# Moving rests, key sums and residual sums of a decoder layer from VectorE to GpSimd

**Trace summary.** The page is one execution under the profiler, slowest core; times in us unless marked ns, Lnnn a source line. Parts: engine busy times, 40 slices in busy tenths (PEclk is TensorE's granted clock), DMA queues, the critical chain, the costliest instruction groups (busy, mean ns, idle before and its releaser), DMA issues. The chain is left out here.

```text
span 1753.7 us, 34517 instructions
## 1 busy us (share of the span) xinstructions
PE 1594.2 (91%) x13452; PEld 1399.0 (80%) x13452; DVE 1264.4 (72%) x2838; ACT 955.0 (54%) x1788; POOL 603.8 (34%) x855
## 2 busy tenths in 40 slices
PE   6999999999997899379999999999999999999964
PEld 4766766767666788269999999999999999999843
DVE  7677767676673777367777777787777877777587
ACT  3565655655653344146556566666665566656442
POOL 2001000110101222154665455744666455743110
PEclk8999999999998999679999999999999999999986
DMA  6534545435320011211010000001010010000000
GB/s 161 144 98 93 136 123 116 95 98 128 76 58 1 1 73 73 94 51 31 20 32 19 26 32 20 32 13 32 20 32 31 14 32 20 32 1 1 1 3 9
DMA packets 32689, 90.90 MB, mean 52 GB/s; under 512 B 8552, under 2 KB 17424, under 8 KB 32528
## 3 DMA queue, kind: packets, MB, share of 16 engines
q1 hardware_dynamic: 32528, 88.71, 19.1%
HBM read 40.43 MB, written 8.91 MB: 28 GB/s over the span
## 5 line engine op out<-in xcount | busy, mean ns | idle before, releaser
L389 DVE TENSOR_TENSOR c_p_lo<-c_turn_ps,c_p_hi 128x512 fp32r<-128x512 f32 x384 | 264.3, 688 | 170.3 <-ACT c_p_hi L338 167.2
L338 ACT ACTIVATE c_p_hi<-c_turn_ps 128x512 fp32r<-128x512 f32 x384 | 228.4, 595 | 233.7 <-PE c_turn_ps L246 232.5
L1027 DVE TENSOR_REDUCE a_chunk_max<-a_side_ps 128x1 f32<-128x512 f32 (+1 forms) x416 | 260.8, 665 | 96.0 <-PE a_side_ps L778 95.7
L356 ACT ACTIVATE c_prob<-c_score_ps,c_neg_max 128x836 f32<-128x836 f32 (+1 forms) x256 | 245.3, 958 | 41.3 <-DVE c_neg_max L427 39.5
L2353 PE MATMUL c_pv_ps<-c_p_hi,c_v_lo 128*128 128x256 f32 (+1 forms) x896 | 261.1, 291 | 0.0
L380 DVE TENSOR_REDUCE c_chunk_max<-c_score_ps 128x1 f32<-128x836 f32 (+2 forms) x384 | 257.1, 721 | 4.7 <-PE c_score_ps L276 4.7
L246 PE MATMUL c_turn_ps<-consts,c_prob 128*128 128x128 f32 (+1 forms) x1792 | 246.9, 275 | 11.5 <-DVE c_p_lo L389 11.3
L2354 PE MATMUL c_pv_ps<-c_p_hi,c_v_hi 128*128 128x256 f32 (+1 forms) x896 | 250.3, 279 | 0.0
L2355 PE MATMUL c_pv_ps<-c_p_lo,c_v_hi 128*128 128x256 f32 (+1 forms) x896 | 250.1, 279 | 0.0
L938 ACT ACTIVATE a_prob<-a_st_ps 128x1024 f32<-128x1024 f32 (+1 forms) x224 | 214.1, 959 | 53.5 <-PE a_st_ps L762 52.8
L246 PEld LDWEIGHTS c_turn_ps<-consts,c_prob 128*128 128x128 f32 (+1 forms) x1792 | 206.3, 140 | 33.4 <-DVE c_p_lo L389 18.7
(11 more groups left out here) (337 smaller groups left out, 2804.7 us busy)
## 6 DMA issues: line engine op xcount, KB each, us to landing
a_stack<-a_k_hi SPq DMA_DIRECT2D x128, 200.1 KB, 4.2
a_stack<-a_k_lo SPq DMA_DIRECT2D x64, 200.1 KB, 4.2
a_ctx<-in_ctx_dram SPq DMA_DIRECT2D x16, 768.0 KB
c_ctx<-in_ctx_dram SPq DMA_DIRECT2D x16, 768.0 KB
absorbed_queries<-b_q_out SPq DMA_DIRECT2D x16, 512.0 KB, 3.3
c_q_raw<-absorbed_queries SPq DMA_DIRECT2D x16, 512.0 KB, 3.3
w<-in_L_ffn_w_dram SPq DMA_DIRECT2D x2, 512.0 KB
fold_raw<-in_L_xattn_Wkv_dram SPq DMA_DIRECT2D x2, 512.0 KB
```

Source lines behind the costliest of these rows:

```text
L338: last = nc.scalar.activation(p_hi[u][:, 4 * c:4 * c + 4, P * j:P * j + P], turn_ps[c % 2][:].rearrange("p (t q) -> p t q", t=4), ACT.Copy)
L356: nc.scalar.activation(prob[s % 2][:, probs_of[c]], score_ps[:, cols], ACT.Exp, bias=neg_max[:, s % 2:s % 2 + 1], accum_out=sums[:, (s // ...
L389: last = nc.vector.tensor_tensor(p_lo[u][part], turn_ps[c % 2][:].rearrange("p (t q) -> p t q", t=4), p_hi[u][part].bitcast(F32), ALU.subt ...
L1027: nc.vector.reduce_max(out, rows, AX_X).then_inc(side_taken, 1)
```

**Timings so far.**

| | us |
|---|---|
| median of 3 runs | 1756.41 (1752.18 to 1757.27) |
| the profiled execution | 1755.67 |
| its span | 1753.7 |
| VectorE busy, whole span | 1264.4 (72%) |
| GpSimd busy, whole span | 603.8 (34%) |
| first work of `rest_of_layer_1` | at 1668.11 |
| residual sums of the mixing layer, groups 0 to 3 | at 1682.18, 1697.91, 1714.05, 1730.44 |

**Reference program.**

```python
# L1_attn: weighted sums over past keys, and the present key with its own factor
k = jnp.exp(jnp.minimum(xm @ Wk.T, K_CLAMP))
kv = k * v
wkv   = jnp.einsum('htu,buhd->bthd', Wm, kvh).reshape(B, T, H * D)
sum_k = jnp.einsum('htu,buhd->bthd', Wm, kh).reshape(B, T, H * D) + K_EPS
rwkv = jax.nn.sigmoid(r) * wkv / sum_k
# L1_ffn: rounding to 256ths, a GELU of straight lines between 33 points, rounding
h = float2fix(jnp.einsum('bsd,df->bsf', x, w1) + b1, 8)
h = pwlin_gelu_basic(h, 8, 8)      # value at the floor in quarters, plus slope times the rest
out = jnp.einsum('bsf,fd->bsd', h, w2) + b2
return float2fix(out, 8)
...
x = x + _L1_attn_ref(_layernorm(x), ...)
x = x + _L1_ffn_ref(_layernorm(x), ...)
```

**Modification.** GpSimd takes three kinds of work from VectorE. The sum of present and past keys (`present_keys`) and the residual sum of the outputs (`sums`, all groups but the last) are moved as they are. The rest of the floor was one operation of two steps on VectorE; on GpSimd it is two operations (`rests`) with a semaphore between them.

```diff
+            def present_keys(n):
+                pool.wait_ge(s.past_done, n + 1)
+                pool.wait_ge(s.k_first, n + 1)
+                nc.gpsimd.tensor_tensor(low[n][:], k_first[n][:], past[n][:, SEQS:2 * SEQS, 0:SEQ], ALU.add).then_inc(s.low_done, 1)
+
+            def rests(n, i):
+                blocks = slice(2 * i, 2 * i + 2)
+                pool.wait_ge(s.left_done, 2 * n + i + 1)
+                nc.gpsimd.tensor_scalar(rest[n][:, blocks], left[n][:, blocks], TO_QUARTER, None, ALU.subtract).then_inc(s.floored, 1)
+                pool.wait_ge(s.floored, 2 * n + i + 1)
+                nc.gpsimd.tensor_tensor(rest[n][:, blocks], rest[n][:, blocks], h[n][:, blocks], ALU.subtract).then_inc(s.rest_done, 1)
+
+            def sums(n):
+                pool.wait_ge(s.o_rounded, n + 1)
+                nc.gpsimd.tensor_tensor(x6[n][:], x6[n][:], x5[n][:], ALU.add).then_inc(s.out_done, 1)
+
...
+            present_keys(0)
             for n in groups:
                 root(n, spread_b, var_b, rstd_b, s.b_spread, s.b_var, s.b_rstd)
+                if n > 0:
+                    sums(n - 1)
+                if n < last:
+                    present_keys(n + 1)
+                rests(n, 0)
+                rests(n, 1)
...
-                dve.wait_ge(s.k_first, n + 1)
-                tt(low[n][:], k_first[n][:], past[n][:, SEQS:2 * SEQS, 0:SEQ], ALU.add).then_inc(s.low_done, 1)
...
-                dve.wait_ge(s.left_done, k)
-                stt(rest[n][:, blocks], left[n][:, blocks], TO_QUARTER, h[n][:, blocks], ALU.subtract, ALU.subtract).then_inc(s.rest_done, 1)
...
-                tt(x6[n][:], x6[n][:], x5[n][:], ALU.add).then_inc(s.out_done, 1)
+                if n == last:
+                    tt(x6[n][:], x6[n][:], x5[n][:], ALU.add).then_inc(s.out_done, 1)
```

More of the change, by code:

```diff
@@ L1860, in rest_of_layer_1 @@
             "gl_done gr_done slope_done rise_done val_done val_rounded")
+        s.floored = sem("floored")
         s.final, s.o_done, s.o_rounded, s.out_done, s.stored = sems("final o_done o_rounded out_done stored")
```

**Estimate beforehand.** VectorE was taken to bound the last 85 us or so. Eight rests at a net 9 to 15 us, plus the key and residual sums, made some 10 to 17 us more: 1769 us, range 1761 to 1776.

**Effect.** Change in run time: +0.53%.

The kernel became slower: 1764.72 us (median of 5 runs, 1763.02 to 1766.96) against 1756.41 us, a ratio of 1.0053 with a 95% interval of 1.0038 to 1.0067. That is 8.3 us more by the medians. The profiled execution took 1764.22 us with a span of 1761.4 us.

What follows compares the result with a forecast made beforehand.

Steps and rivals of the forecast that it cites:

- VectorE sets the pace: In the last 85 us or so, VectorE's own pieces follow one another through every group and it hardly idles.
- 8.5 us were the most to win: Eight rests, four key sums and three residual sums taken off VectorE: 8.5 us, the most the change can win.
- GpSimd's two rests of a group just fit in time: Two rests take GpSimd 5.2 us; VectorE came to the second use 5.9 us after the first floor: little slack.
- the engines would collide: Beside the rests, almost every VectorE operation is of the kind that lost 0.35 of 0.50 us shared with GpSimd.
- The size of the collision: Each rest costs 2.6 us x 0.7 to 1.0, less 0.69 saved: 1.1 to 1.9 us, eight times 9 to 15.
- The key sums and residual sums: Key sum between scan and reciprocal, slower with two handoffs, about +0.3 us each; residual sum meets `normalise`, about +0.2.
- 10 to 17 us more: Whole kernel: net cost of eight rests plus the key and residual sums, together some 10 to 17 us slower.

**Why the prediction held, and where its sum was too high.**

The main cause of the 8.3 us is that GpSimd, while it works out the rests, holds up VectorE, which sets the pace: VectorE's own untouched operations took longer. With the rests alone on GpSimd they lost 1.30 us a rest (most of it on two operations: the slope took 1164 ns instead of 684, the rounding of the values 898 instead of 427), while the move saves 0.73 us a rest (from the start of a floor to the start of the operation behind the rest it was 1.07 us before; without the rest, and with nothing held up, it was 0.34 us). The back of each group, from the first rounding of the hidden rows to the end of the last rounding of the values, took 10.27 us instead of 8.6.

Two kinds of operation were held up. The slope and the product with the rest, which read two tiles, lost 0.59 of the 1.30 us. In the run in which GpSimd was about as busy but only filled tiles, the slope was back at 0.68 us and the product at 0.69, so it is GpSimd's reads that hold these up. The scalar passes over one tile, the floor and the two roundings, lost the other 0.71 us. For them reading is not needed: in the run of fills they lost 0.93 us a rest. That a late rest costs the time is ruled out: in that run the tile came as late, 3.0 us after the floor, and nothing waited for it.

Point by point:

- That VectorE sets the pace here held. The records of its untouched operations grew by 13.6 us, which is more than the 8.5 us taken off; that difference, 5.1 us, and some 3 us more of idle time are nearly all of the kernel's 8.3 us. That 8.5 us were the most to win was not put to the test: no run moved the rests without hold-ups.
- That GpSimd's two rests of a group just fit in time held, though a rest took GpSimd 3.1 us and not the 2.6 estimated: the second was there at 1696.33 in the first group, and VectorE came to it at 1697.32.
- That the engines would collide, as one pair of products in the first layer showed before the change (VectorE's took 1.04 us instead of 0.69 beside GpSimd's), held.
- The size of the collision was the step that missed. The forecast was that VectorE loses 0.7 to 1.0 of GpSimd's 2.6 us, 1.1 to 1.9 us net a rest, 9 to 15 us in all. It lost 1.30 us, half of 2.6, and the backs grew by 0.83 us a rest, 6.7 us in all. Two things made the hold-up less. The first of GpSimd's two steps, taken as equal to the second, cost VectorE 0.37 us where the second cost 0.68, each as the only step (both steps together cost 1.30, more than those two added). And an operation of VectorE that has already begun makes GpSimd lose instead: with the second step alone, GpSimd took 1.38 us in one place and 1.65 beside a running slope, and GpSimd had time to spare. The trace before the change showed this side too. Of eight such pairs in the first layer the forecast took the only one in which GpSimd's product began first; in the other seven VectorE's began 0.03 to 0.05 us ahead and kept its 0.68 or 0.69 us, and GpSimd's took 1.55 or 1.56 us instead of 1.05. One of the seven:

```profile
588.79 0.69 DVE L1756 TENSOR_TENSOR b_k_bd<-b_kq,b_scaled 128x512 f32<-128x512 f32 x1 [0.56 <-POOL b_kq L1347]
588.83 1.55 POOL L1351 TENSOR_TENSOR b_q_bd<-b_kq,consts 128x512 f32<-128x512 f32 x1
```

- With the rests gone from its order, VectorE also came too early for ScalarE, which the sum did not have. In the kernel after it stood idle in front of the second rounding of the hidden rows, 0.48 us in the second group and 0.82 in the fourth, where it had never waited before. This is the row of the second group:

```profile
1709.23 0.43 DVE L2132 TENSOR_SCALAR d_h<-d_h 128x512 f32<-128x512 f32 x1 [0.48 <-ACT d_h L1982]
```

With the rests alone on GpSimd this wait was 0.19 us a rest in the mean. The 1.30 us of hold-ups and this wait, less the 0.73 us saved, are 0.76 of the 0.83 us a rest.
- The key sums and residual sums were put at +0.3 and +0.2 us each, 1.8 us together. With them alone on GpSimd the fronts of the four groups, each from the residual sum of the mixing layer to the first rounding of the hidden rows, grew by 0.6 us; in the kernel after, the first key sum, which lies ahead of the first front, put the scan and the reciprocal 2.33 us apart instead of 2.01. That is 0.9 us, half of the estimate: part of the VectorE time saved came through.
- One cost was not foreseen: TensorE ran slower. These rows are windows of some 4 us behind the last rounding of the first and of the second group, in the kernel before and then in the kernel after (window, its length, busy us and instructions of PE, PEld, DVE, ACT and POOL, then the granted clock as a share of full speed, the DMA share and GB/s):

```profile
1698.00:1702.00 4.00, 1.56 (x10) 1.17 (x10) 3.76 (x14) 2.08 (x3) 0.94 (x2) 1.00 0.02 5
1714.20:1718.20 4.00, 1.62 (x10) 1.25 (x10) 3.76 (x14) 2.09 (x3) 0.93 (x2) 0.71 0.04 11
```

```profile
1699.20:1703.50 4.30, 2.20 (x9) 1.91 (x10) 3.72 (x13) 2.09 (x3) 1.67 (x3) 0.50 0.00 0
1717.80:1722.00 4.20, 2.09 (x9) 1.80 (x9) 3.63 (x14) 2.09 (x3) 1.67 (x3) 0.50 0.00 0
```

Behind the first group the clock stood at 1.00, 2.4 GHz, before and at 0.50, 1.2 GHz, after; behind the second it was 0.71 in the mean and then 0.50. Ahead of the first group's second half of output products TensorE had been idle 0.29 us in the one kernel and 1.43 us in the other, with another 2.94 us ahead of the first half. The products then took 1.22 and 1.06 us instead of 0.71 and 0.61, and VectorE waited 0.33 us for them. With the rests alone on GpSimd the clock was 0.50 in both windows, and the fronts of these two groups' successors were 0.66 and 0.41 us longer than before; with the key and residual sums alone it was 1.00 and 0.73, about as before. So about 1 us of the 8.3 goes with the lower clock. That the longer idle time lowered the clock fits these rows, and no run took it apart from the rest. The Trainium skill, TensorE: Matmul & The Clock Gate, section "What's actually happening", has the two clock levels that the rows show.
- The forecast added up to 10 to 17 us more (10.8 to 17.1, worked out to the end) and named 1769 us. The measured 8.3 us lie below that sum; the range of 1761 to 1776 us, which began lower than the sum, held them. The hold-up was put too high, and the lower clock and the wait for ScalarE, which were left out, made up part of the difference; to that extent the nearness is luck.

**What to carry to other kernels.**

Before work is moved from VectorE to an idle GpSimd, look at what VectorE does meanwhile. Where its operations read two tiles of SBUF or are fast scalar passes, as here, an idle GpSimd need not be free: here 0.73 us of VectorE's time was bought for 1.30 us of hold-ups, and even with one of the two steps left out the kernel was no faster than before (ratios 1.0004 and 1.0007). The sign to look for in a trace is an untouched instruction whose mean has grown.

**What the runs showed of the hardware that was not expected.**

- A fill by GpSimd, which reads nothing, held a fast scalar pass of VectorE up until it ended: 1.75 to 2.30 us for passes of 0.43 us, while two-input operations under the next fill kept their 0.67 to 0.69 us.
- A scalar subtraction on GpSimd takes longer than a subtraction of two tiles of the same 128x512 (1.60 against 1.52 us where each was the only step of the rest, 1.77 against 1.37 us where both were run) and held VectorE up for less, 0.37 against 0.68 us a rest: a whole pass of 0.43 us went through inside a record of 1.62 us. The Trainium skill, SBUF — State Buffer, section "Who interferes with whom", has the second of two contenders blocked until the first ends. This row differs; what GpSimd does in the part of its record where VectorE passes was not measured.
